# Pools kept in SBUF and summed on small tiles of TensorE, in a blur, group norm and mixed max pooling kernel

## The edit

- All pools stay in SBUF in four buffers. Radius 5 overwrites radius 2, and radius 6 overwrites radius 1. Tables, their stores and the indirect DMAs are gone.
- The sum runs in 4 rounds of 16 columns. Each of its seven terms (x and radius 1 to 6) takes, per round, 16 matmuls with 32 by 32 weights. Terms 0 to 3 (and 4 in rounds 2 and 3) are summed first and copied by ScalarE to SBUF in place of x (the base). Radius 5 may overwrite radius 2 in a round only when that round's base matmuls are done. Later the base comes back through an identity matmul of 128 by 128 and the last terms are added.
- The blur works on tiles of 16 by 8 input pixels, 13 by 8 outputs.
- Halves are stored from the middle column outwards, so the exchanged column belongs to the first chunk of a radius and not to the last.
- Radius 1 shares the maximum of a pair between two neighbouring outputs, in each direction: two operations on half the elements and two on all, not four on all. Its chunks are 6 to 10 columns.
- The score is worked out after radius 3's third chunk (before: after radius 5's third).

```diff
-CUTS = [0, 8, 16, 32, 48, 60]
+TCOL, IROWS = 8, 16
+ROW_TILES = 10
+CUTS1 = [0, 6, 14, 22, 30, 38, 46, 54, 64]
+CC = 16
+ORDER = ([(1, c) for c in range(CHUNKS1)] + [(r, c) for r in (2, 3, 4) for c in range(ROUNDS)]
+         + [(5, 0), (5, 1), (5, 2), (6, 0), (5, 3), (6, 1), (6, 2), (6, 3)])
-THEN_LOADS = ["region0", "xc2", "region1", "xc3", "region2", "xc4", "region3", "region4", "region5"]
-SCORE_AFTER = (5, 2)
+SCORE_AFTER = (3, 2)
+LOADS = ["xc0", "xc1", "sample", "region0", "xc2", "region1", "xc3", "region2", "xc4", "region3", "xc5", "region4",
+         "xc6", "region5", "xc7", "xc8"]
+QUAD = 32
+EARLY = 4
+        pools = {1: pool1[:], 2: pool2, 3: pool3, 4: pool4, 5: pool2, 6: pool1[:]}
...
+                    rows = P if i + 1 < TILE_COLS else LAST_TILE
+                    sp.dma_start(blur_in[0:rows, i], own_c[0:rows, i]).then_inc(xc_in[i], 16)
...
+            for radius in range(1, POOLS):
+                buf = pools[radius]
+                sp.wait_ge(pool_chunk, pool_count(radius, 0))
                 for half in range(2):
                     mine, other = slice(half * OWN, (half + 1) * OWN), slice((1 - half) * OWN, (2 - half) * OWN)
-                    sp.dma_start(buf[mine, COLS + 1], buf[other, COLS]).then_inc(neighbour_in, 16)
...
-                        sp.wait_ge(pool_chunk, radius * CHUNKS)
...
-                    table = odd_tables[i][radius // 2][:, a - i * GCOLS:b - i * GCOLS] if radius % 2 else even_tables[radius // 2 - 1][:, a:b]
-                    sp.dma_start(table, pool_buf[buf][:, 1 + a:1 + b]).then_inc(table_out[buf][c], 16)
...
+                    sp.dma_start(buf[mine, 0], buf[other, 1]).then_inc(neighbour_in, 16)
+            for k in range(ROUNDS - 1):
+                sp.wait_ge(sum_out, BLOCKS * (k + 1))
+                sp.dma_start(out[k], round_cols(own, k).rearrange("p w h -> p (w h)")).then_inc(stored, 16)
...
-            pool.indirect_dma_start(slot[EVEN], None, even_tables.rearrange("r p w (h a) -> (r p w h) a", a=1),
-                                    bass.IndirectOffsetOnAxis(addr[:, EVEN:EVEN + 1], 0)).then_inc(gathered_even, 16)
...
-                pool.indirect_dma_start(slot[ODD][:, a * H:b * H], None, odd_tables[i].rearrange("r p w (h a) -> (r p w h) a", a=1),
-                                        bass.IndirectOffsetOnAxis(addr[:, ODD:ODD + 1], 0)).then_inc(gathered_odd[i], 16)
...
+            def blur(t):
+                last = t + 1 == TILE_COLS
+                pe.wait_ge(xc_in[t], 16)
...
+                if not last:
+                    pe.wait_ge(xc_in[t + 1], 16)
...
+                    b = min(a + OROWS, (r // HALF_TILES + 1) * HALF_ROWS)
+                    dst = conv_ps[bank_no % CONV_RING][:, 0:outs * (H if last else HALF_ROWS)].rearrange("p (w h) -> p w h", w=outs)
...
+                        rows = LAST_TILE if t + ahead + 1 == TILE_COLS else P
+                        first = AHEAD if ahead else 0
...
-                            mat = mats[:, TCOL:TCOL + outs - 1, 0:b - a] if ahead else mats[:, 0:outs, 0:b - a]
...
+                            mats = blur_mat[0:rows, half * MAT_COLS:(half + 1) * MAT_COLS].rearrange("p (o q) -> p o q", q=OROWS)
+                            mat = mats[:, TCOL:TCOL + LAG, 0:b - a] if ahead else mats[:, 0:outs, 0:b - a]
+                            mm = nc.tensor.matmul(dst[mine, first:outs, a - top:b - top], blur_in[0:rows, t + ahead, r, mine], mat,
+                                                  start=(ahead == 0), stop=(ahead == 1 or last))
...
-            def add_weighted(bank_no, term, src, start=False, stop=False):
-                return nc.tensor.matmul(out_ps[bank_no % len(out_ps)][:], diag[:, term, :], src, start=start, stop=stop)
...
-            for first in range(0, PE_BANKS, len(out_ps)):
...
-                    add_weighted(i, D_OWN, columns(own, i), start=True)
-                pe.wait_ge(gathered_even, 16)
-                for i in banks:
-                    add_weighted(i, D_EVEN, gathered_columns(EVEN, i))
-                for i in banks:
-                    pe.wait_ge(gathered_odd[i * BANK_COLS // GCOLS], 16)
-                    add_weighted(i, D_ODD, gathered_columns(ODD, i))
-                for i in banks:
-                    pe.wait_ge(pool_chunk, (POOLS - 1) * CHUNKS + sum((i + 1) * BANK_COLS > start for start in CUTS))
-                    add_weighted(i, D_LAST, columns(pool_buf[1], i), stop=True).then_inc(bank_done, 1)
...
+            def add_term(k, term, start=False, stop=False):
+                cols = round_cols(pools[term] if term else own, k)
+                ends = []
+                for j in range(BLOCKS):
+                    for i in range(BLOCKS):
+                        lanes, quad = slice(i * QUAD, (i + 1) * QUAD), slice(j * QUAD, (j + 1) * QUAD)
+                        mm = nc.tensor.matmul(sum_ps[k % 2][i][quad], weights[lanes, term],
+                                              cols[lanes, j * QCOLS:(j + 1) * QCOLS].rearrange("p w h -> p (w h)"), start=start, stop=stop)
+                        if j == BLOCKS - 1:
+                            ends.append(mm)
+                return ends
+            pe.wait_ge(coef_ready, 2)
+            pe.wait_ge(pool_chunk, pool_count(EARLY - 1, ROUNDS - 1))
+            for k in range(ROUNDS):
+                if k == 1:
+                    pe.wait_ge(add_out, 1)
+                elif k > 1:
+                    pe.wait_ge(base_out, BLOCKS * (k - 1))
+                late = k >= ROUNDS // 2
+                for term in range(EARLY):
+                    ends = add_term(k, term, start=(term == 0), stop=(term == EARLY - 1 and not late))
+                if late:
+                    pe.wait_ge(pool_chunk, pool_count(EARLY, k))
+                    ends = add_term(k, EARLY, stop=True)
+                for mm in ends:
+                    mm.then_inc(base_done, 1)
+            def begin_sum(k):
+                if k < 2:
+                    pe.wait_ge(base_out, BLOCKS * (k + 3))
+                else:
+                    pe.wait_ge(sum_out, BLOCKS * (k - 1))
+                for i in range(BLOCKS):
+                    nc.tensor.matmul(sum_ps[k % 2][i][:], identity, round_bank(k, i), start=True, stop=False)
+                if k < ROUNDS // 2:
+                    pe.wait_ge(pool_chunk, pool_count(EARLY, k))
+                    add_term(k, EARLY)
...
+            def end_sum(k):
+                pe.wait_ge(pool_chunk, pool_count(6, k))
+                for mm in add_term(k, 6, stop=True):
+                    mm.then_inc(sum_done, 1)
+            for k in range(2):
+                begin_sum(k)
+                pe.wait_ge(pool_chunk, pool_count(5, k))
+                add_term(k, 5)
+            end_sum(0)
+            end_sum(1)
+            for k in range(2, ROUNDS):
+                begin_sum(k)
+                pe.wait_ge(pool_chunk, pool_count(5, k))
+                add_term(k, 5)
+                end_sum(k)
...
+            act.wait_ge(add_mm, 1)
+            nc.scalar.copy(out_add[:], small_ps[:, 0:BLOCKS]).then_inc(add_out, 1)
+            for k in range(ROUNDS):
+                for i in range(BLOCKS):
+                    act.wait_ge(base_done, BLOCKS * k + i + 1)
+                    nc.scalar.copy(round_bank(k, i), sum_ps[k % 2][i][:]).then_inc(base_out, 1)
+            act.wait_ge(add_out, 1)
+            for k in range(ROUNDS):
+                for i in range(BLOCKS):
+                    act.wait_ge(sum_done, BLOCKS * k + i + 1)
+                    nc.scalar.activation(round_bank(k, i), sum_ps[k % 2][i][:], ACT.Identity, bias=out_add[:, i:i + 1]).then_inc(sum_out, 1)
...
+                return CUTS1[c], CUTS1[c + 1] - CUTS1[c]
+            def column_pairs(c):
+                a, n = span1(c)
+                dve.wait_ge(blurred, bank_of(a + n + 1))
+                src = own[:, 1 + a:1 + a + n].rearrange("p (k s) h -> p k s h", s=2)
+                dst = halves[c % 2][:, 0:n // 2 * H].rearrange("p (k h) -> p k h", h=H)
+                made["pairs"][c] = stepped(tt(dst, src[:, :, 0], src[:, :, 1], ALU.max))
+            def columns1(c):
+                a, n = span1(c)
+                both = halves[c % 2][:, 0:n // 2 * H].rearrange("p (k h) -> p k h", h=H).unsqueeze(2).to_broadcast([P, n // 2, 2, H])
+                src = own[:, a:a + 1]
+                third = bass.AP(src.tensor, src.offset, [[PLACES * H, P], [2 * H, n // 2], [3 * H, 2], [1, H]])
+                dst = along[c % 2][:, 0:n, 1:1 + H].rearrange("p (k s) h -> p k s h", s=2)
...
+            def row_pairs(c):
+                a, n = span1(c)
+                src = along[c % 2][:, 0:n, 1:1 + H].rearrange("p w (j s) -> p w j s", s=2)
+                dst = halves[c % 2][:, 0:n * HALF_ROWS].rearrange("p (w j) -> p w j", j=HALF_ROWS)
+                dve.wait_ge(step, made["cols"][c])
+                made["rows"][c] = stepped(tt(dst, src[:, :, :, 0], src[:, :, :, 1], ALU.max))
...
+            def rows1(c):
```

(161 more changed lines are left out.)

428 lines of the change are left out of this document (147 added, 281 removed).

## The computation

```python
# x: (2, 256, 128, 128) float32; group norm over 32 groups of 8 channels
x = x + blur4x4(group_norm(x))              # depthwise, circular borders
y = group_norm(x)
gap = mean(y, over pixels)                  # one number per image and channel
s = relu(relu(gap @ w1.T + b1) @ w2.T + b2) # score of a channel, a real number
q_s = clip(floor(s), 0, 5); q_b = q_s + 1
pools = [maxpool(y, k) for k in (1, 3, 5, 7, 9, 11, 13)]   # radius 0 to 6
out = x + (s - q_s) * pools[q_b] + (q_b - s) * pools[q_s] + y
```

## Baseline

| quantity | before |
|---|---|
| median of 3 runs | 226.5 us (224.95 to 226.51) |
| the profiled execution, slowest core | span 227.5 us (all cores 215.7 to 227.5) |
| busy: VectorE | 171.6 us, 75% |
| busy: TensorE matmul | 132.1 us, 58% |
| busy: ScalarE | 59.6 us, 26% |
| busy: GpSimd | 26.6 us, 12% |
| DMA | 60.97 MB, mean 268 GB/s |
| chain that ended last | DMA 33%, VectorE 25%, TensorE 22%, issue 14% |

### Profiler output for the unedited kernel

How to read it: one execution, slowest core, us unless ns; L and a number is a source line. 1 busy time by engine, 2 the same in 40 slices (tenths; PEclk the granted TensorE clock), 3 DMA queues, 4 the chain that set the end, 5 groups by cost and what they waited for, 6 DMA issues and landing times.

```text
span 227.5 us, 5617 instructions; the slowest of 8 cores (215.7 to 227.5 us)
## 1 busy us (share of the span) xinstructions
PE 132.1 (58%) x2492; PEld 98.8 (43%) x2492; DVE 171.6 (75%) x187; ACT 59.6 (26%) x122; POOL 26.6 (12%) x83
## 2 busy tenths in 40 slices
PE   0000697656889786828463873000214938999993
PEld 0000697555789785827453863000202403444440
DVE  0457339941999999999999899999999996946000
ACT  2000003120739699630634300000005000002602
POOL 5778920000000000000000000000003000100000
PEclk9999999959999998896678585555555686888887
DMA  5999999999826467799999999999955999390485
GB/s 104 301 329 279 263 246 248 228 220 349 253 109 236 139 219 254 196 340 339 292 357 331 375 317 346 337 359 353 359 230 187 320 281 380 136 360 9 184 354 200
DMA packets 12440, 60.97 MB, mean 268 GB/s; under 512 B 2120, under 2 KB 3004, under 8 KB 9636
## 3 DMA queue, kind: packets, MB, share of 16 engines
q1 hardware_dynamic: 9392, 39.97, 55.1%
q10 hardware_dynamic: 2592, 12.26, 17.2%
q0 software_dynamic: 432, 8.39, 10.5%
HBM read 35.12 MB, written 25.17 MB: 265 GB/s over the span
## 4 chain that ended last, share of the span: by engine, by line
DMA 33%; DVE 25%; PE 22%; issue 14%; SPq 4%; ACT 0%; POOLq 0%; DVEq 0%
DMA arena<-in_own_c 12%; PE conv_ps L545 10%; DMA arena<-even_tables,addr 8%; DVE along L714 8%; DMA arena<-arena 7%; DMA even_tables<-arena 6%; DVE arena L729 5%; PE conv_ps L473 5%; DVE pool_odd L729 4%; DVE along L717 3%; PE pair_ps L545 3%; DVE own L690 2%; DVE pool_odd L732 2%; PE pair_ps L487 1%; PE small_ps L545 1%
## 5 line engine op out<-in xcount | busy, mean ns | idle before, releaser
L487 PE MATMUL pair_ps<-arena 128*32 128x98 f32 x1536 | 45.8, 281 | 20.2 <-issue 19.0
L487 PEld LDWEIGHTS pair_ps<-arena 128*32 128x32 f32 x1536 | 41.2, 126 | 23.3 <-issue 21.2
L473 PE MATMUL conv_ps<-blur_mat,arena 116*64 116x104 f32 (+4 forms) x660 | 33.3, 263 | 9.8 <-issue 8.7
L473 PEld LDWEIGHTS conv_ps<-blur_mat,arena 116*64 116x64 f32 x660 | 31.1, 154 | 12.0 <-issue 11.6
L585 ACT ACTIVATE arena<-arena,neg_shift 128x1024 f32<-128x1024 f32 x24 | 28.5, 1189 | 24.4 <-DMA arena<-in_groups_x 24.0
L714 DVE TENSOR_TENSOR along<-pool_odd 128x1024 f32<-128x1024 f32 (+3 forms) x18 | 28.1, 1575 | 2.0 <-DMA pool_odd<-pool_odd 1.9
L729 DVE TENSOR_TENSOR pool_odd<-along 128x1024 f32<-128x1024 f32 (+3 forms) x18 | 28.3, 1575 | 0.2
L729 DVE TENSOR_TENSOR arena<-along 128x1024 f32<-128x1024 f32 (+3 forms) x18 | 28.1, 1573 | 0.0
L545 PE MATMUL conv_ps<-arena,diag 128*128 128x512 f32 x36 | 21.0, 742 | 4.4 <-DMA arena<-even_tables,addr 4.4
L690 DVE SCALAR_TENSOR_TENSOR own<-conv_ps,own_r,own 128x512 f32<-128x512 f32 (+1 forms) x17 | 11.8, 722 | 13.9 <-PE conv_ps L473 13.9
L714 DVE TENSOR_TENSOR along<-arena 128x1024 f32<-128x1024 f32 (+3 forms) x12 | 18.7, 1573 | 1.3 <-DMA arena<-arena 1.3
(11 more groups left out here) (138 smaller groups left out, 124.7 us busy)
## 6 DMA issues: line engine op xcount, KB each, us to landing
arena<-in_groups_x ACTq DMA_DIRECT2D x18, 665.0 KB, 6.2
odd_tables<-pool_odd SPq DMA_DIRECT2D x6, 1024.0 KB, 15.1
even_tables<-arena SPq DMA_DIRECT2D x4, 1024.0 KB, 19.0
arena<-in_groups_x SPq DMA_DIRECT2D x6, 665.0 KB, 34.2
arena<-in_own_c SPq DMA_DIRECT2D x3, 1120.0 KB
own<-in_own_t SPq DMA_DIRECT2D x3, 1024.0 KB, 10.9
odd_tables<-pool_odd SPq DMA_DIRECT2D x6, 512.0 KB, 11.6
odd_tables<-pool_odd SPq DMA_DIRECT2D x3, 768.0 KB, 20.8
```

Source lines behind the costliest of these rows:

```text
L473: mm = nc.tensor.matmul(dst[mine, first:outs, a:b], blur_in[:, n + ahead, r, mine], mat, start=(ahead == 0), stop=(ahead == 1 or outs == 1))
L487: mm = nc.tensor.matmul(dst[mine], packed[g % PACKS][:, n * PATCH:(n + 1) * PATCH], region[g % TILES][:, r:r + NR, c:c + NC], start=(turn ...
```

## Timing with the edit

New time over old: 0.9255, so faster.

The changed kernel takes 209.3 us (median of 4 runs, 208.15 to 211.6) where the kernel before takes 225.8 us beside it: a ratio of 0.9255 with a 95% interval of 0.9204 to 0.9306, about 17 us faster. The profiled execution spans 207.0 us on its slowest core and 201.1 us on its fastest. DMA moved 32.29 MB instead of 60.97 MB. The prediction had 188 us and a range that ended at 202 us: faster, as forecast, but by less than half as much.

A forecast was written before the change was run, and what follows sets the result against it. The prediction took VectorE's pooling to bound the kernel's middle: radius 1 ends near 76 us, 100 us for radii 2 to 6 brings the last pool near 176 us, and some 12 us of end give 188 us, range 180 to 202 us.

The forecast's parts named there:

- The direction: Whole kernel: chance of faster by over 1% 0.94, within 1% 0.01, slower 0.05.
- the end: Behind the last pool: identity round of 4.2 us, two terms, four copies and the store, some 12 us, where 33 us stood.
- forecast of 1.05 us for a term: Late sums on TensorE: sixteen 32 by 32 matmuls cost about 1.05 us if row tiles overlap, 4.2 us if not.
- one identity round: Late sums on TensorE: after the last but one chunk an identity round of 4.2 us comes, before two terms.
- Radii 2 to 6: VectorE's pooling after radius 1, with the score: unchanged, 100 us, so the last pool ends near 176 us.
- Radius 1, the step that failed: VectorE's first pooling stage: shared pairs cut 36.7 to 27.5 us, smaller chunks mostly save a 4.78 us wait; ends near 76 us.

## Review

### Why the prediction was half right

**The direction, and the end.** The prediction said that behind the last pool a short end of 12 us replaces 33 us, if row tiles of TensorE overlap. Measured are 14.6 us for 33.5 us on the slowest cores. Sixteen 32 by 32 matmuls of 512 columns start within 0.12 us and run together. On the timeline of the base sum at full clock, five terms took 5.26 us, 1.05 us each; with whole-array matmuls a term took 3.43 us. With those in the same kernel, everything else kept and only the weighting left out, the time was 264.4 us. The main cause of the gain is the end of the kernel: the last sums work on pools that are already in SBUF, most of their terms are taken while VectorE still pools, and small tiles make that cheap enough. On cores 4 to 7 it shortened the time behind the last pool by 13.3 us (27.2 to 13.9 us, means) of the 14.1 us between the two profiled executions.

The 33 us were read from a core whose granted clock was 0.81 there; where it was 1.00 the old end took 26 to 28 us, and a whole-array matmul 0.86 us and not 1.05 us. The forecast of 1.05 us for a term rests on that matmul at the lower clock, so that it met the 1.05 us measured at full clock by luck. The end is 2.6 us longer than forecast. The prediction had one identity round (the 128 by 128 matmuls that bring the base back) begin after the last but one chunk. In the trace the identity matmuls of the third round stand ahead of them: they took 5.4 us from 187.6 us, at first at a granted clock of 0.50, beside 3.6 us for those of the fourth round, which ran from 195.3 to 198.9 us, wholly behind the last pool (192.4 us). What each of the two is worth wasn't measured.

**Radii 2 to 6.** Forecast were 100 us; measured 98.3 us. This held only because radius 1 was late: with radius 1 done at 71 us the same work and its waits took 121.9 us.

**Radius 1, the step that failed.** The prediction took VectorE's own work as the limit (36.7 us cut to 27.5 us by shared pairs, a wait saved by smaller chunks) and had radius 1 end near 76 us. It ended at 94.1 us. These 18.1 us are nearly the whole miss: with -1.7 us for radii 2 to 6 and 2.6 us for the end they make the 19.0 us between 188 us and the 207.0 us of the profiled execution. VectorE waited 26.3 us there for blurred banks from TensorE, where it had waited 13.9 us. The work that shared pairs and small chunks saved turned into waiting. Undoing the shared pairs cost only 2.9 us, for some 9 us of work. Halving the pair products that stand between the blur tiles cut the time by 9.7 us, to 200.7 us, and with all of them behind the blur radius 1 ended at 71 us.

What the prediction left out is TensorE's order: ten groups of 1.6 us stand ahead of the last blurred bank, 16 us beside 27 us of blur, and stalls and the lower clock behind them add some 13 us (7 us of stalls; 18 us of work at granted clocks of 0.58 to 0.71 instead of 1, 6 us). These are 56 of the 62 us from the start of the first blur record to the end of the last. The change itself made the order worse: in the kernel before eight groups stood there, and the blur ended at 82.3 us and not at 87.5 us. No run took the two added groups away alone. The new blur tiles helped little: 8 columns take 3.16 us, against twice 1.77 us.

**A second limit just behind it, also left out.** With all pair products moved behind the blur, in the full computation, radius 1 ended at 71 us, even ahead of the forecast, and the time was 209.6 us, unchanged. Radius 3 overwrites regions that the pair products still read, and the score needs all 24 groups; VectorE, in program order, waited 14.1, 5.2 and 4.2 us for them. The groups' path on TensorE reached the score at 126 us in the changed kernel, and VectorE arrived there at 128.9 us: an earlier radius 1 alone is worth about 3 us at most. So the forecast's 188 us needed both paths to be short, and it had looked at one.

**What sets the second path.** With 12 MB of region transfers left out the time was 202.0 us and the pair products ended at 109.7 us instead of 120.3 us, so the transfers lengthen it, most likely through the stalls of TensorE's stream, in part through late regions. With the pair products behind the blur as well it was 202.3 us, and there ScalarE set 2.93 us for a group of 1.58 us on TensorE, as it takes the squares of the own part in the same order. How much of the 24 groups' time in the changed kernel is due to stalls, clock and ScalarE each stays open.

### What to carry to other kernels

Before work is taken off an engine, look at what its producer delivers in that stage: the waits of VectorE for TensorE were 13.9 us in the profile before, and the records woven between the tiles it waited for could be counted there. Then follow the order of the second longest path to the next meeting point (here the score, and the buffers that a later stage overwrites): where two paths meet within 3 us, taking 23 us off one of them gave nothing. A weighted sum with one weight per partition wastes a whole-array matmul; on 32 by 32 tiles it was 3.3 times as fast (3.43 to 1.05 us a term).

### What the hardware showed that was not expected

- TensorE stalls of 3.9 us (4.8 us in the kernel before) inside a run of matmuls, 127 or 128 records apart or a multiple of it, in both kernels; after 57 us they were fewer and shorter when the region transfers were cut from 12 MB to one row in 35. The instruction queue moved one packet of 16.4 KB for about 260 records of TensorE (26 packets for 6724, 19 for 4984), and in the changed kernel each of the ten stalls over 0.5 us up to 126 us ended 2.2 to 3.1 us after such a packet began.
- The granted clock fell towards its lower level (1.2 GHz) behind some of these stalls: 0.58 from 57.7 to 61.8 us after 3.9 us without a matmul, so that such a stall is paid twice. Behind the stall of 2.3 us that ended at 110.2 us it was 1.00.
- Small matmuls with fewer columns took less time, but by less than in proportion: 104 and 78 columns took 44 ns a record (1.77 us for 40), 104 and 39 columns 39.5 ns (3.16 us for 80), 11% less time for 21% fewer columns (the weights had 116 rows in the first and 128 in the second).
